# Four edits around TensorE's waits in a two-layer gated transformer kernel

## Chip, cores and metric

One Trainium2 chip, eight cores. Each core computes one of the eight batch elements by itself; the cores share nothing but the memory. The metric is the device time in microseconds of the slowest core, from one launch.

## The reference, cut to what matters

```
x = x + tanh(g_xattn[0]) * cross_attention_16_heads(layernorm(x), ctx, masks)     # "xattn", layer 0
x = x + tanh(g_ffn[0])   * mixture_attention(layernorm(x), 16 experts q,k,v,o)    # "ffn", layer 0
x = x + tanh(g_xattn[1]) * wkv_scan(w, u, layernorm(x), ctx)                      # layer 1
x = x + tanh(g_ffn[1])   * top1_of_8_experts(layernorm(x), W, b)                  # layer 1
```

x and ctx are 128 x 256 per core, float32. In layer 0 the layer norm is over the last axis: (x - m) / sqrt(v + eps). The first attention has 16 heads of 8 channels over 256 queries and 256 keys. In the mixture each of the 128 tokens has 16 expert weights w; q, k, v are sums over experts of w times a projection, and the output is the sum over experts of (w times attention output) times the expert's output matrix.

## The kernel before

The program is written out by hand: each of five engines has its own list of instructions, in order, and semaphores join them. TensorE (PE) is the engine with the most work; where float32 accuracy is needed at the fast matmul rate, an operand is split in a rounded high part ("hi", float32r) and the rest ("lo").

**Start.** SyncE (SP) issues the loads one after the other. VectorE (DVE) makes the mean and variance of x; GpSimd (POOL) makes the root rstd[] by a power (L390), then clears column starts, the second half of k_pad (L396, two fills), max_rows (L397) and v_pad, which lies in arena (L398), then two small strided fills that wait for L398. DVE meanwhile writes x_masked (L671), the normalised x, xn_masked[] (L673, done signalled on xn_ready), the low part of the query bias (aux_low, L661), x_centred (L675), and the first quad's keys: keys_stacked(0) (L643), first_keys (L638), queries_stacked(0) (L648).

The heads are done in four quads. For each quad PE projects keys and queries; ScalarE (ACT) copies the rounded part out of PSUM (key_hi L466, query_hi L478); DVE adds the low part (keys_stacked L643, queries_stacked L648). For quads 0 and 1 the keys are then spread over k_pad by ACT and DVE copies (key_copies, L473); for quads 2 and 3 by four DMAs (load_blocks, L345), which wait until all four quads are stacked and all of k_pad is clear. PE's scores_for_maxima(n), n = 0 to 15, makes head n's scores; DVE takes the maxima (L687). scores_for_maxima(4), the first of quad 1, waits for the ACT copies and the queries of quad 1. Between n = 4 and n = 5 PE has two small router matmuls that wait for DVE's sim_sq (L719); n = 5 is followed by project_values, whose bias matmuls have one row. keep_warm issues matmuls on ones whose result nobody reads.

**Expert weights.** Sixteen experts of 128 x 768 elements are loaded: six whole (w_f), ten through four raw slots. For each of the ten, ACT or DVE writes w_hi (expert_hi, L462), POOL writes w_lo = raw - w_hi (expert_lo, L408), and the slot's next load, issued by SP, waits for both. expert_lo(1) to expert_lo(4) also wait for max_ready of quads 0 to 3 on POOL.

**Output weights.** output_weights makes, for each of the 16 experts, a 128 x 128 tile of that expert's weight: the stationary side is column e of sel_r[], spread to 128 columns, the moving side wT[]. Both have 32 rows here (16 experts, hi and lo). It runs in two groups of eight matmuls, around the two fp32 matmuls on patT. The output projection (16 fp32 matmuls and then pairs in float32r) follows.

**Layer 1.** DVE takes x2 (L844), its statistics (L631 to L633), x2_centred (L849); POOL makes rstd3 (L390 again, the helper root); DVE then makes scale_diag (L852), on which PE's transposes, the scans and everything after them hang. POOL's last_lo pieces (L435, four of 128 x 512) prepare the last experts' weights, which PE needs some 15 us later. Three of them stand ahead of that root and one behind it.

Of the kernel before, what the change touches and what calls it, by code (L numbers as in the profile page):

```python
# [6 lines left out]
ACT = mybir.ActivationFunctionType  # L7
AX = mybir.AxisListType
F32 = mybir.dt.float32
F32R = mybir.dt.float32r  # L10
U32 = mybir.dt.uint32

P = 128
# [4 lines left out]
QUADS = NH // 4  # L18
NE = 16
# [27 lines left out]
SEL = slice(IOTA.stop, IOTA.stop + NE)  # L47
# [43 lines left out]
def flamingo_two_layers(nc, x, keys_in, ctxT, consts, wq_stack, aux, cols, rows, wqkv, wo, w1, b1, out):  # L91
    es = ExitStack()
    with es:
        def sb(name, shape, dt=F32):
            return es.enter_context(nc.sbuf_tensor(name, shape, dt))
# [7 lines left out]
        const_sb = sb("const_sb", [P, SEL.stop])  # L103
# [52 lines left out]
        xT_sq = sb("xT_sq", [P, CC, P])  # L156
        lg, gated, pos, fb, w_e = (sb(n, [P, NE]) for n in ("lg", "gated", "pos", "fb", "w_e"))
        w_out_scale, out_factor = sb("w_out_scale", [P, NE]), sb("out_factor", [P, 1])
        w_parts, wT = sb("w_parts", [P, 2 * NE], F32R), sb("wT", [2 * NE, P], F32R)
        sel_r = sb("sel_r", [2 * NE, NE], F32R)  # L160
        top8, topi_f, topi = sb("top8", [P, 8]), sb("topi_f", [P, 8]), sb("topi", [P, 8], U32)
        inact, ngmax, esum, ersum = (sb(n, [P, 1]) for n in ("inact", "ngmax", "esum", "ersum"))
        raw_slots = sb("raw_slots", [P, RAW_SLOTS * CC * QKV])
# [52 lines left out]
        bank = [es.enter_context(nc.psum_tensor(f"bank{i}", [P, 512], F32)) for i in range(8)]  # L216
# [14 lines left out]
        identr_ready = sem("identr_ready")  # L231
# [13 lines left out]
        wparts_act, wparts_lo, wT_mm, wT_ready = (sem(n) for n in ("wparts_act", "wparts_lo", "wT_mm", "wT_ready"))  # L245
# [133 lines left out]
        def _(eng):  # L379
            g = nc.gpsimd  # L380
# [11 lines left out]
            root(var_eps[:], (ve_ready, 1), rstd[:], rstd_ready)  # L392
            for column, value in ((o_ext[:, :, 0:1], NEG_START), (p_sum[:, 0:1], 0.0), (q_sum[:, 0:1], 0.0)):
                g.memset(column, value).then_inc(start_columns, 1)
            for quad in range(2, QUADS):
                g.memset(k_pad[:, quad].bitcast(F32), 0.0).then_inc(kpad_clear, 1)  # L396
            g.memset(max_rows[:].bitcast(F32), 0.0).then_inc(maxrows_clear, 1)  # L397
# [34 lines left out]
            def last_lo(piece):  # L432
                c, cols_ = piece // 2, slice(piece % 2 * 2 * T, (piece % 2 + 1) * 2 * T)
                eng.wait_ge(w1hi_ready, c + 1)
                g.tensor_tensor(w1_lo[:, c, cols_], w1_raw[:, c, cols_], w1_hi[:, c, cols_].bitcast(F32),  # L435
                                ALU.subtract).then_inc(w1lo_ready, 1)

            eng.wait_ge(walo_ready, 2)
            for piece in range(3):
                last_lo(piece)  # L440
            root(var_eps3[:], (ve3_ready, 1), rstd3[:], rstd3_ready)
            last_lo(3)

            eng.wait_ge(den_ready, 1)
            eng.wait_ge(sums_ready, 1)
# [8 lines left out]
        def _(act):  # L454
# [5 lines left out]
            def expert_hi(e):  # L460
                act.wait_ge(w_in[e % RAW_SLOTS], 16 * (e // RAW_SLOTS + 1))
                a.activation(w_hi[:, e], w_raw[e % RAW_SLOTS], ACT.Copy).then_inc(whi_act, 1)  # L462

            def key_hi(quad):
                act.wait_ge(k_mm, quad + 1)
                a.activation(hi_k[:, quad, :], bank[quad][:, 0:T], ACT.Copy).then_inc(hik_ready, 1)  # L466

            def key_copies(quad, heads):

                act.wait_ge(k_stacked, quad + 1)  # L470
                act.wait_ge(kpad_clear, quad + 1)
                for j in heads:
                    a.activation(k_pad[32 * j:32 * j + 32, quad, j, :], hi_k[32 * j:32 * j + 32, quad, :].bitcast(F32),  # L473
                                 ACT.Copy).then_inc(kblock_act, 1)
# [37 lines left out]
            key_hi(0)  # L512
            query_hi(0)
            key_copies(0, range(KEYS_BY_DVE, 4))
            key_hi(1)
            expert_hi(0)
            for quad in range(2, QUADS):
                key_hi(quad)
            key_copies(1, range(4))
            for quad in range(1, QUADS):  # L520
                query_hi(quad)
            act.wait_ge(ld_const, 16)
            a.activation(ident_r[:], ident, ACT.Copy).then_inc(identr_ready, 1)
            a.activation(sel_r[:], const_sb[0:2 * NE, SEL], ACT.Copy).then_inc(identr_ready, 1)
            act.wait_ge(ld_row, 16)
            act.wait_ge(tanh_done, 1)
            a.activation(tanh_x[:], row_sb[:, NE:NE + 2], ACT.Tanh).then_inc(tanh_done, 1)
            a.activation(tanh_f[:], row_sb[:, NE + 2:NE + 4], ACT.Tanh).then_inc(tanh_done, 1)
            a.activation(sgate[:], row_sb[:, 0:NE], ACT.Exp, scale=-1.0).then_inc(sg_exp, 1)
            for e in HI_BEFORE[1:]:  # L530
                expert_hi(e)
            padded_values()
            for c in range(CC):
# [32 lines left out]
            for e in HI_AFTER[3:]:  # L566
                expert_hi(e)
            act.wait_ge(wT_mm, 1)
            a.activation(wT[:], bank[7][0:2 * NE, 2 * P:3 * P], ACT.Copy).then_inc(wT_ready, 1)

            def output_hi(piece):
                first, last = WO_PIECES[piece]
# [50 lines left out]
        def _(eng):  # L623
# [231 lines left out]
            keysT = [bank[KEYS_BANKS[c]][:, 0:P] for c in range(CC)]  # L855
            eng.wait_ge(dve, d.n)
            eng.wait_ge(wfull_ready, CC)
            eng.wait_ge(start_columns, 3)
            for c in range(CC):
                eng.wait_ge(kn_T, c + 1)  # L860
                v.tensor_tensor_scan(o_ext[:, c, 1:P + 1], w_full[:, c, :], keysT[c], NEG_START, op0=ALU.add,  # L861
# [85 lines left out]
        def _(pe):  # L947
# [3 lines left out]
            def mm(out_, lhsT, rhs, start, stop):  # L951
                return nc.tensor.matmul(out_, lhsT, rhs, start=start, stop=stop)  # L952
# [283 lines left out]
            def output_weights(experts):  # L1236

                pe.wait_ge(identr_ready, 2)
                pe.wait_ge(wT_ready, 1)
                for e in experts:  # L1240
                    ps = bank[WOUT_BANKS[e // 4]]
                    if e % 4 == 0:
                        banks[WOUT_BANKS[e // 4]].take(pe, wa_ready, len(WA_GROUPS))
                    mm(ps[:, e % 4 * P:(e % 4 + 1) * P], sel_r[:, e:e + 1].to_broadcast([2 * NE, P]), wT[:], True, True
                       ).then_inc(wout_mm, 1)


# [236 lines left out]
```

## Time and profile before

| what | value |
|---|---|
| median of 3 runs | 97.18 us (96.98 to 98.2) |
| profiled execution, its own time | 98.49 us |
| its slowest core's span (first to last instruction) | 96.7 us (core 2; others 93.6 to 96.3) |
| busy: PE / DVE / ACT / POOL | 86.2 / 60.5 / 38.9 / 39.8 us |
| share of PE on the chain that ended last | 70% |
| DVE / ACT / POOL on that chain | 13% / 3% / 2% |

A busy time is a sum over instructions; PE's is high because the engine also runs matmuls that only keep it active. The profile gives, for each stretch, the TensorE clock that was granted, as a share of 2.4 GHz: 1.00 is 2.4 GHz, 0.50 is 1.2 GHz.

### The profile page before, as it was taken

The numbers are of one execution on the slowest core, as the hardware profiler recorded it, in microseconds if no ns is written. First come the engines' busy times: TensorE is split into PE (matmuls) and PEld (weight loads), VectorE is DVE, ScalarE is ACT, GpSimd is POOL, SyncE is SP. The second block draws the span as 40 slices with busy tenths as digits, with TensorE's granted clock in tenths as the row PEclk, the third lists the DMA queues.
The fourth block names the chain that finished last, engine by engine and source line by source line (L and its number), as shares of the span: only waits on it lengthen the run. The fifth ranks groups of instructions, "written<-read, shape, count | busy, mean of one in ns | idle before, by whom it ended". The sixth has DMA issues, their size and how long they took to land.

```text
span 96.7 us, 1550 instructions; the slowest of 8 cores (93.6 to 96.7 us)
## 1 busy us (share of the span) xinstructions
PE 86.2 (89%) x518; PEld 70.4 (73%) x518; DVE 60.5 (63%) x174; ACT 38.9 (40%) x93; POOL 39.8 (41%) x42
## 2 busy tenths in 40 slices
PE   5878982999999999999999999999997697899960
PEld 5655871889996648854787788888896696798750
DVE  2489697905998323249967338668007799759670
ACT  6501799752896865604601034518400060041100
POOL 7995070270563860972570000891964301420000
PEclk9999999555999999999999999985999999999997
DMA  2898997698974452999957700000000000000001
GB/s 63 124 277 250 300 273 252 188 184 252 292 223 125 150 144 57 267 314 308 340 208 192 215 27 7 0 0 0 0 0 0 0 0 10 0 0 0 0 0 54
DMA packets 8753, 12.31 MB, mean 127 GB/s; under 512 B 669, under 2 KB 7973, under 8 KB 8746
## 3 DMA queue, kind: packets, MB, share of 16 engines
q1 hardware_dynamic: 6666, 10.12, 38.4%
q10 hardware_dynamic: 2080, 2.10, 6.8%
q8 instruction: 4, 0.07, 0.3%
q14 instruction: 3, 0.02, 0.1%
HBM read 11.82 MB, written 0.13 MB: 124 GB/s over the span
## 4 chain that ended last, share of the span: by engine, by line
PE 70%; DVE 13%; DMA 4%; ACT 3%; issue 3%; POOL 2%; SPq 1%; DVEq 0%; POOLq 0%
PE bank L952 69%; DMA keys_sb<-in_keys_in 4%; DVE xn_masked L673 2%; ACT k_pad L473 2%; DVE hi_k L940 2%; DVE scale_diag L852 1%; ACT w_hi L462 1%; POOL probs L446 1%; POOL probs L450 1%; DVE o_ext L861 1%; DVE p_sum L881 1%; PE bank L1101 1%; DVE mx L687 1%; DVE q_sum L877 1%; POOL rstd L390 1%
## 5 line engine op out<-in xcount | busy, mean ns | idle before, releaser
L408 POOL TENSOR_TENSOR w_lo<-raw_slots,w_hi 128x768 fp32r<-128x768 f32 x10 | 18.3, 1840 | 21.7 <-DVE max_rows L697 9.3
L952 PE MATMUL bank<-ones 128*128 128x256 f32 x81 | 14.1, 325 | 2.2 <-DVE ones L651 1.2
L952 PEld LDWEIGHTS bank<-ones 128*128 128x128 f32 x81 | 12.4, 223 | 3.0 <-DVE ones L651 1.2
L687 DVE TENSOR_REDUCE mx<-bank 128x2 f32<-128x512 f32 x16 | 10.5, 686 | 3.6 <-PE bank L952 3.5
L488 ACT ACTIVATE probs<-bank 128x512 f32<-128x512 f32 x16 | 8.6, 605 | 2.5 <-PE bank L952 2.4
L952 PE MATMUL bank<-k_pad,q_stack 128*128 128x256 f32 x32 | 7.7, 326 | 1.6 <-DVE q_stack L648 1.3
L952 PE MATMUL bank<-w_f,xT_f 128*128 128x512 f32 (+1 forms) x24 | 8.6, 490 | 0.0
L952 PE MATMUL bank<-q_stack_max,k_pad 128*128 128x256 f32 x40 | 7.9, 294 | 0.0
L952 PE MATMUL bank<-w_hi,xT_hi 128*128 128x512 f32 (+1 forms) x24 | 7.7, 383 | 0.0
L806 DVE SCALAR_TENSOR_TENSOR qkv<-bank,w_e,qkv 128x256 f32<-128x256 f32 (+1 forms) x14 | 5.8, 412 | 2.9 <-PE bank L952 2.8
L952 PEld LDWEIGHTS bank<-k_pad,q_stack 128*128 128x128 f32 x32 | 5.6, 215 | 2.2 <-ACT k_pad L473 1.5
L952 PE MATMUL bank<-w_lo,xT_hi 128*128 128x512 f32 (+1 forms) x24 | 6.8, 347 | 0.0
L429 POOL TENSOR_TENSOR max_rows<-probs,q_stack 128x1024 fp32r<-128x1024 f32 x1 | 2.4, 2364 | 10.7 <-ACT q_stack L574 10.7
L462 ACT ACTIVATE w_hi<-raw_slots 128x768 fp32r<-128x768 f32 x8 | 6.4, 831 | 0.7 <-issue 0.7
L952 PEld LDWEIGHTS bank<-q_stack_max,k_pad 128*128 128x128 f32 x40 | 5.9, 190 | 1.0 <-ACT q_stack_max L482 0.4
L952 PE MATMUL bank<-w_hi,xT_lo 128*128 128x512 f32 (+1 forms) x24 | 6.3, 344 | 0.0
L435 POOL TENSOR_TENSOR w_lo<-raw_slots,w_hi 128x512 fp32r<-128x512 f32 x4 | 5.0, 1278 | 2.4 <-ACT w_hi L578 2.4
L952 PEld LDWEIGHTS bank<-w_f,xT_f 128*128 128x128 f32 x24 | 4.2, 191 | 2.5 <-issue 2.4
L806 DVE SCALAR_TENSOR_TENSOR qkv_odd<-bank,w_e,qkv_odd 128x256 f32<-128x256 f32 (+1 forms) x14 | 5.7, 407 | 0.0
L952 PEld LDWEIGHTS bank<-w_hi,xT_hi 128*128 128x128 f32 x24 | 4.4, 189 | 1.5 <-issue 0.8
L952 PE MATMUL bank<-probs,hi_k 128*128 128x256 f32 x16 | 5.4, 513 | 0.0
L952 PEld LDWEIGHTS bank<-w_lo,xT_hi 128*128 128x128 f32 x24 | 4.4, 188 | 0.6
(235 smaller groups left out, 173.5 us busy)
## 6 DMA issues: line engine op xcount, KB each, us to landing
raw_slots<-in_wqkv SPq DMA_DIRECT2D x10, 384.0 KB, 6.0
w_f<-in_wqkv SPq DMA_DIRECT2D x6, 384.0 KB, 8.1
probs<-in_wo ACTq DMA_DIRECT2D x2, 1024.0 KB, 12.8
arena<-in_w SPq DMA_DIRECT2D x1, 1024.0 KB, 11.7
raw_slots<-in_w SPq DMA_DIRECT2D x1, 1024.0 KB, 6.5
const_sb<-in_consts SPq DMA_DIRECT2D x1, 272.0 KB, 6.7
wq_sb<-in_wq_stack SPq DMA_DIRECT2D x1, 256.0 KB, 4.2
k_pad<-hi_k SPq DMA_DIRECT2D x4, 64.0 KB, 2.8
```

The source lines that it names most:

```text
L390: g.tensor_tensor(dst, ve, minus_half[0:ve.shape[0], 0:ve.shape[1]], ALU.pow).then_inc(done, 1)
L408: g.tensor_tensor(w_lo[:, e], w_raw[e % RAW_SLOTS], w_hi[:, e].bitcast(F32), ALU.subtract).then_inc(wlo_ready, 1)
L429: g.tensor_tensor(wo_lo[piece], wo_sb[:, first:last, :], wo_hi[piece].bitcast(F32), ALU.subtract).then_inc(wolo_ready, 1)
L435: g.tensor_tensor(w1_lo[:, c, cols_], w1_raw[:, c, cols_], w1_hi[:, c, cols_].bitcast(F32), ALU.subtract).then_inc(w1lo_ready, 1)
L462: a.activation(w_hi[:, e], w_raw[e % RAW_SLOTS], ACT.Copy).then_inc(whi_act, 1)
L473: a.activation(k_pad[32 * j:32 * j + 32, quad, j, :], hi_k[32 * j:32 * j + 32, quad, :].bitcast(F32), ACT.Copy).then_inc(kblock_act, 1)
L488: a.activation(probs[:, n % PROB_SLOTS], bank[prob_bank(n)][:].rearrange("p (c t) -> p c t", c=CC), ACT.Exp, scale=XATTN_SCALE).then_inc(e ...
L673: v.tensor_scalar(xn_masked[:], x_masked, rstd[:], None, ALU.mult).then_inc(xn_ready, 1)
L687: v.tensor_reduce(mx[:, :, n // 4, n % 4], bank[max_bank(n)][:].rearrange("p (c s) -> p c s", c=CC), axis=AX.X, op=ALU.max).then_inc(p1_re ...
L806: v.scalar_tensor_tensor(dst, src, w_e[:, e:e + 1], dst, ALU.mult, ALU.add).then_inc(read, 1)
L940: instruction = v.scalar_tensor_tensor(acc, src, weight, x2[:] if e == 0 else acc, ALU.mult, ALU.add)
L952: return nc.tensor.matmul(out_, lhsT, rhs, start=start, stop=stop)
```

## The change

1. POOL: after the column starts, wT[] (now 128 x 128) is cleared; then POOL waits for xn_ready before the clears of k_pad, max_rows and v_pad.
2. ACT: key_hi(1) to key_hi(3), then query_hi(1), then the four copies of quad 1; queries 2 and 3 follow. expert_hi(0), which stood between key_hi(1) and key_hi(2), goes behind the three small activations after them, ahead of expert_hi(1).
3. sel_r[] and wT[] have 128 rows: rows 32 to 127 are zero in both. The 16 matmuls are as many as before.
4. POOL: the fourth last_lo piece goes ahead of the root of rstd3.

```diff
-        w_parts, wT = sb("w_parts", [P, 2 * NE], F32R), sb("wT", [2 * NE, P], F32R)
-        sel_r = sb("sel_r", [2 * NE, NE], F32R)
+        w_parts, wT = sb("w_parts", [P, 2 * NE], F32R), sb("wT", [P, P], F32R)
+        sel_r = sb("sel_r", [P, NE], F32R)
...
                 g.memset(column, value).then_inc(start_columns, 1)
+            g.memset(wT[:].bitcast(F32), 0.0).then_inc(start_columns, 1)
+            eng.wait_ge(xn_ready, 1)
             for quad in range(2, QUADS):
                 g.memset(k_pad[:, quad].bitcast(F32), 0.0).then_inc(kpad_clear, 1)
...
-            for piece in range(3):
+            for piece in range(4):
                 last_lo(piece)
             root(var_eps3[:], (ve3_ready, 1), rstd3[:], rstd3_ready)
-            last_lo(3)
...
             key_copies(0, range(KEYS_BY_DVE, 4))
-            key_hi(1)
-            expert_hi(0)
+            for quad in range(1, QUADS):
+                key_hi(quad)
+            query_hi(1)
+            key_copies(1, range(4))
             for quad in range(2, QUADS):
-                key_hi(quad)
-            key_copies(1, range(4))
-            for quad in range(1, QUADS):
                 query_hi(quad)
...
-            a.activation(sel_r[:], const_sb[0:2 * NE, SEL], ACT.Copy).then_inc(identr_ready, 1)
+            a.activation(sel_r[:], const_sb[:, SEL], ACT.Copy).then_inc(identr_ready, 1)
...
-            for e in HI_BEFORE[1:]:
+            for e in HI_BEFORE:
                 expert_hi(e)
...
-            a.activation(wT[:], bank[7][0:2 * NE, 2 * P:3 * P], ACT.Copy).then_inc(wT_ready, 1)
+            act.wait_ge(start_columns, 4)
+            a.activation(wT[0:2 * NE, :], bank[7][0:2 * NE, 2 * P:3 * P], ACT.Copy).then_inc(wT_ready, 1)
...
-            eng.wait_ge(start_columns, 3)
+            eng.wait_ge(start_columns, 4)
...
-                    mm(ps[:, e % 4 * P:(e % 4 + 1) * P], sel_r[:, e:e + 1].to_broadcast([2 * NE, P]), wT[:], True, True
+                    mm(ps[:, e % 4 * P:(e % 4 + 1) * P], sel_r[:, e:e + 1].to_broadcast([P, P]), wT[:], True, True
```

## Rows read from the trace of the kernel before

**Rows 1.** Cores view: span of three cores and their mean granted clock.
```profile
core 0: 95.0 us, clock 0.964
...
core 2: 96.7 us, clock 0.940
...
core 4: 93.8 us, clock 0.982
```

**Rows 2.** Busy time by stretch, cores 0, 2, 4; PEclk is the granted clock.
```profile
core 0: us, PE busy (x) PEld busy (x) DVE busy (x) ACT busy (x) POOL busy (x), PEclk, DMA share, GB/s
...
17.00:25.00 8.00, 8.00 (x37) 7.31 (x38) 5.03 (x13) 4.26 (x12) 2.77 (x3) 0.57 0.90 223
...
65.00:69.00 4.00, 4.00 (x26) 3.69 (x24) 2.24 (x4) 3.12 (x4) 1.63 (x3) 1.00 0.00 0
...
core 2: us, PE busy (x) PEld busy (x) DVE busy (x) ACT busy (x) POOL busy (x), PEclk, DMA share, GB/s
...
65.00:69.00 4.00, 4.00 (x13) 3.22 (x13) 2.41 (x4) 3.12 (x4) 1.62 (x2) 0.62 0.00 0
...
core 4: us, PE busy (x) PEld busy (x) DVE busy (x) ACT busy (x) POOL busy (x), PEclk, DMA share, GB/s
...
17.00:25.00 8.00, 8.00 (x59) 7.37 (x60) 7.16 (x19) 6.90 (x18) 4.19 (x4) 1.00 0.84 216
57.00:61.00 4.00, 3.93 (x30) 3.45 (x28) 2.51 (x10) 1.93 (x3) 3.21 (x2) 1.00 0.02 4
61.00:65.00 4.00, 4.00 (x13) 3.19 (x12) 3.39 (x6) 2.47 (x4) 1.62 (x2) 0.57 0.00 0
```

**Rows 3.** Timeline of core 2, DVE, POOL and PE, 6.5 to 9.8 us (start, length).
```profile
6.50 0.95 POOL L397 MEMSET max_rows<- 128x1024 f32 x1
6.66 1.83 DVE L673 TENSOR_SCALAR xn_masked<-arena,rstd 128x256 f32<-128x256 f32 x1
7.39 0.95 POOL L398 MEMSET arena<- 128x1024 f32 x1
...
8.63 1.19 PE L952 MATMUL bank<-xn_masked,wq_sb 128*128 128x256 f32 x2 [0.39 <-DVE xn_masked L673]
...
9.07 0.33 DVE L675 TENSOR_SCALAR x_centred<-x_sb,mv 128x256 f32<-128x256 f32 x1
...
9.33 0.46 DVE L643 SCALAR_TENSOR_TENSOR hi_k<-hi_k,keys_sb,bank 128x256 fp32r<-128x256 f32 x1
```

**Rows 4.** Timeline of core 2, ACT, POOL and PE, 11 to 17 us.
```profile
11.77 0.84 ACT L462 ACTIVATE w_hi<-raw_slots 128x768 fp32r<-128x768 f32 x1
...
12.76 1.83 POOL L408 TENSOR_TENSOR w_lo<-raw_slots,w_hi 128x768 fp32r<-128x768 f32 x1 [4.18 <-ACT w_hi L462]
...
13.04 1.72 ACT L473 ACTIVATE k_pad<-hi_k 32x256 fp32r<-32x256 f32 x4
...
15.79 0.47 PE L952 MATMUL bank<-k_pad,q_stack 128*128 128x256 f32 x2 [1.35 <-DVE q_stack L648]
...
16.83 0.26 PE L952 MATMUL bank<-ones,sim_sq 128*16 128x1 f32 x4 [0.57 <-DVE sim_sq L719]
```

**Rows 5.** Timeline of core 4, PE's weight loads: the first group on sel_r.
```profile
58.34 0.96 PEld L952 LDWEIGHTS bank<-wT,sel_r 32*128 32x128 f32 x8
```

**Rows 6.** Timeline around the root of rstd3: core 0.
```profile
67.70 3.81 POOL L435 TENSOR_TENSOR w_lo<-raw_slots,w_hi 128x512 fp32r<-128x512 f32 x3 [2.37 <-ACT w_hi L578]
...
71.91 0.34 DVE L849 TENSOR_SCALAR probs<-x,mv 128x256 f32<-128x256 f32 x1
72.07 0.59 POOL L390 TENSOR_TENSOR rstd<-var_eps,minus_half 128x1 f32<-128x1 f32 x1 [0.56 <-DVE var_eps L633]
72.63 1.26 POOL L435 TENSOR_TENSOR w_lo<-raw_slots,w_hi 128x512 fp32r<-128x512 f32 x1
72.76 1.21 DVE L852 TENSOR_SCALAR scale_diag<-const_sb,rstd 128x128 f32<-128x128 f32 x1 [0.51 <-POOL rstd L390]
```

**Rows 7.** The same root in core 2's timeline.
```profile
73.92 0.59 POOL L390 TENSOR_TENSOR rstd<-var_eps,minus_half 128x1 f32<-128x1 f32 x1 [2.29 <-DVE var_eps L633]
```

## The prediction

> **What bounds the kernel now.** I read the cores view first: one program, yet spans from 93.8 to 96.7 us, and the shorter core has the higher mean clock [rows 1]. Then busy time by stretch. PE is busy without a break from 17 us to beyond 69 us in all three cores, so there every loss of clock is lost time. Two falls of the clock, from 2.4 to 1.2 GHz, make the spans. The first comes soon after 17 us: core 0 has 0.57 from 17 to 25, core 4 has 1.00, and starts 59 matmuls there instead of 37 [rows 2]. The second comes behind the output-weight matmuls: core 4 has 0.57 from 61 to 65, core 2 has 0.62 from 65 to 69, core 0 keeps 1.00 [rows 2]. So core 0 has the first fall alone, core 4 the second alone, core 2 both. The second takes 4 x (1 - 0.57) = 1.7 us, and indeed core 2 ends 96.7 - 95.0 = 1.7 behind core 0 [rows 1]. Without any fall a core would need 93.8 - 1.7 = 92.1 us; the first one costs 95.0 - 92.1 = 2.9.
>
> Then the timeline of the places that the diff touches. At the start DVE's xn_masked takes 1.83 us, while x_centred, the same kind of instruction on the same size, takes 0.33: it lies across two POOL clears, from inside the first to just behind the second, and isn't let in between them [rows 3]. Then, with ScalarE's copies, PE stands idle 1.35 us ahead of scores 4 and 0.57 us ahead of the router's sums at 16.83 [rows 4]. Near the end scale_diag (half of x_centred's elements) takes 1.21 us beside POOL's fourth subtraction [rows 6]. The chain of waits is PE for 70%.
>
> **Part 1, the clears wait.** It frees xn_masked: 1.83 - 0.33 = 1.5 us, so xn_ready comes at about 7.0 instead of 8.5. Queued behind POOL's new wait are the clears of k_pad, max_rows and v_pad. They now run from about 7.1, four at the pace of 7.39 - 6.50 = 0.89 us each [rows 3], to 10.7. But that is where DVE comes to x_centred, also a form that was held by a clear: before, it started 9.07 - 8.49 = 0.6 us behind xn_masked's end [rows 3], so now at about 7.6. If it is held in the same way it ends at 10.8 instead of 9.40, and keys_stacked(0) behind it starts at 10.8 instead of 9.33: 1.5 us won, 1.5 us lost further down. The bounds are 0 and +1.5 for the first keys; I take +1.5, since the row shows DVE kept out across the seam of two clears. The clear of wT is one eighth of a 0.89 us fill and lies in the time in which POOL now waits.
>
> The Trainium skill (SBUF — State Buffer, Who interferes with whom) says that the pair of ports goes to whichever instruction issues first, and that the other blocks until the first finishes. By that alone x_centred would get in at the first seam, near 8.0, and the first keys would be earlier than now; the row, with its seam passed over, speaks against this.
>
> **Part 2, ScalarE's order.** I follow the queues with every step as long as it is now. With the delay: keys_stacked(0) to 11.25, queries_stacked(0) to 12.1, scores 0 at about 12.2. ACT's two copies of quad 0 end at 12.15, the three key_hi at 13.1, query_hi(1) at 13.7, since query 1 is a matmul that follows scores 0; then the four copies of quad 1, 1.72 us [rows 4], to 15.4. On DVE the maxima of heads 0 and 1 and the stacking of quads 1 to 3 fill the time to 15.15, where queries_stacked(1) now finds its input (before it waited for ACT, behind the copies) and ends at 15.6. Scores 4 start at about 15.7, before at 15.79; sim_sq allows the router's sums at about 16.75, before 16.83 [rows 4]. So the reorder pays back the delay, and the sum for the start is -0.1 to 0: I take 0. If the copies' cover failed, it would be up to +1.5.
>
> expert_hi(0) later: w_lo(0), 1.83 us [rows 4], runs from about 17.6 to 19.4 instead of to 14.6. Behind it on SP hang the load of expert 4 and the loads queued after it, at most 4.8 us later; they feed a stage that starts past 40 us, so 0. On POOL it lies beside DVE's writing of the first maxima, which may be held to 19.4 (up to 1.1 us, hidden while PE runs at half clock). On ACT 0.84 us [rows 4] more stand ahead of the padded values and of query_with_max(0): in a core at half clock PE gets there later than ACT, so 0; in a core with full clock I charge it in full, 0.8.
>
> **The first fall.** It came after a stretch in which PE was idle for 1.92 of some 2.4 us in two pieces [rows 4]. After the change one part of this idle time lies earlier, ahead of scores 0, and what is left, about 0.5 before scores 4 and 0.6 before the router, is less. The one-row bias matmuls at 18 us stay. The falls come at another moment in each core, so I expect fewer cores to fall, not none, and the slowest of eight counts: 0 in the forecast, -2.9 + 0.8 = -2.1 at the other end.
>
> **Part 3, 128 rows.** Sixteen matmuls stay sixteen; a group of eight takes 0.96 us with 32 rows [rows 5], and columns don't change, so I add 0. Ahead of the second fall core 4's PE is busy 3.93 of 4.00 us [rows 2], so idleness isn't its reason; what is unusual in that stretch is that 16 matmuls fill only a quarter of the array's rows. I take it that full rows, zeros too, keep the clock: -1.7 in a core with the second fall, 0 in the others. Bounds 0 and -1.7.
>
> The Trainium skill (TensorE: Matmul & The Clock Gate, What's actually happening) says that the gate follows how busy the PE has been recently. Taken as the engine's busy time, that would leave the second fall as it is; the 3.93 of 4.00 ahead of it speaks against that reading.
>
> **Part 4, the last subtraction.** In core 2 POOL is idle for 2.29 us ahead of the root [rows 7]: a piece of 3.81 / 3 = 1.27 us [rows 6] fits, and scale_diag shrinks from 1.21 to about 0.25: -0.95. But that room is there because the second fall held PE back. In core 0, without it, the idle time is 0.56 us [rows 6]: the three pieces end at 71.5, the fourth at 72.7, so the root starts at 72.7 instead of 72.07, and x2_centred, which came at 71.91, is held until the root is through at 73.3. scale_diag then runs from 73.4 to 73.7, before to 73.97: -0.3. Once part 3 works every core is of this kind, so the two gains don't add up. Bounds +0.1 and -0.95; I take -0.3.
>
> **Sum.** Core 2: 96.7 - 1.7 (second fall) - 0.3 (tail) = 94.7. Core 0: 95.0 - 0.3 = 94.7. Around the span lie 98.49 - 96.7 = 1.8 us: 96.5 us. The profiled execution was slower than the median of the runs, 97.18, whose span would be 95.4: there probably no core had both falls. Against the median that is -0.7%; a measurement of this kernel can hardly tell 2% from no change.
>
> **Rivals.**
> A. The first fall goes too, in every core. For it: less idle time ahead of it. Against: the slowest of eight cores decides, and the bias matmuls stay. The clean core's 92.1 - 0.3 + 0.8 = 92.6, plus 1.8: 94.4 us.
> B. Slower: the clears hold x_centred, and the reorder doesn't pay it back, because DVE, which has no gap left from keys_stacked(0) on, becomes the bound. Price up to 1.5: 98.0 us. It decides from the point where queries_stacked(1) ends later than now, so that scores 4 start after 15.79. Against: my timeline has 0.1 us to spare, no more.
> C. Zero rows don't count, and the change doesn't do what part 3 says. Then a core with both falls has 96.7 - 0.95 = 95.7, plus 1.8: 97.5 us.
> D. DVE is let in between two clears, as the first finishes. x_centred ends near 8.2 and the start gains what PE's first query allows, the 0.39 us that PE is idle ahead of it [rows 3]: 96.1 us. The page on SBUF named above has this rule.
>
> **Chances.** Forecast 0.48, A 0.24, B 0.13, C 0.10, D 0.05. The likeliest case is 96.5. Range 94.4 to 98.0: it reaches from A to B. Faster by over 2% (under 95.2) is A and a little of the rest, 0.27; slower by over 2% (over 99.1) is B with the maxima's hold of 1.1 us on top, 0.06; the rest 0.67.
>
> **What would show it.** xn_masked near 0.35 us; x_centred at 2 to 3 us, with its end at the end of the clears; scores 4 within 0.2 us of 15.8. No core below 1.00 between the output weights and the root. POOL's fourth subtraction ahead of a root that starts 0.6 us later after var_eps3, with x2_centred stretched to more than 1 us. At least one core near 0.57 from 17 to 25 us. I am wrong if x_centred isn't held, if a fall stays behind the output weights, or if all cores keep full clock from 17 us on.

## The result and the profile after

The changed kernel takes 94.27 us (median of 6 runs, 93.37 to 95.71) against 97.69 us (96.95 to 98.47) for the kernel before beside it: ratio 0.959, 95% interval 0.950 to 0.968. It is faster by 4%. The ratios here and below leave out the slower executions, most of them with one die at a lower clock (by the medians of all, it is 3.5%), and a kernel without a ratio below had too few others. Forecast were 96.5 us and no change that can be measured, with a range from 94.4. Its profiled execution took 94.65 us.

The cores view (core, span, mean granted clock) answers [rows 1]: the spans are 89.3 to 92.9 us instead of 93.6 to 96.7, and three cores have full clock throughout.

```profile
core 0: 89.3 us, clock 1.000
...
core 2: 89.6 us, clock 1.000
...
core 5: 92.9 us, clock 0.960
...
core 7: 90.0 us, clock 1.000
```

Busy time by stretch of core 5, the slowest, answers [rows 2]. The last column but two is the granted clock. The first fall is there as in core 0 of before (0.57), the second isn't.

```profile
17.00:25.00 8.00, 8.00 (x41) 7.67 (x40) 5.98 (x12) 5.30 (x14) 5.31 (x4) 0.57 0.70 170
...
61.00:65.00 4.00, 3.97 (x23) 3.58 (x24) 2.87 (x6) 1.26 (x3) 2.98 (x2) 1.00 0.02 4
65.00:69.00 4.00, 4.00 (x31) 3.86 (x30) 0.97 (x2) 2.14 (x3) 2.66 (x3) 1.00 0.00 0
```

The start in core 5's timeline (start, length, engine, line) answers [rows 3]. The normalised x takes 0.35 us. x_centred comes 0.51 us behind the start of the first clear and is through at 8.34, 0.73 us later: it was let in between the two k_pad clears, which take 2.14 us instead of two times 0.9. The forecast had it held to 10.8.

```profile
6.68 0.35 DVE L674 TENSOR_SCALAR xn_masked<-arena,rstd 128x256 f32<-128x256 f32 x1
...
7.10 2.14 POOL L398 MEMSET k_pad<- 128x1024 f32 x2 [2.25 <-DVE xn_masked L674]
...
7.61 0.73 DVE L676 TENSOR_SCALAR x_centred<-x_sb,mv 128x256 f32<-128x256 f32 x1
...
8.73 0.48 DVE L644 SCALAR_TENSOR_TENSOR hi_k<-hi_k,keys_sb,bank 128x256 fp32r<-128x256 f32 x1 [0.39 <-ACT hi_k L467]
```

Further on in the same timeline, against [rows 4]: scores 4 at 14.29 instead of 15.79, the router's sums at 15.33 instead of 16.83. w_lo(0) starts 3.6 us later and holds DVE's first rounded maxima for 1.39 us, while PE has work.

```profile
14.29 0.47 PE L953 MATMUL bank<-k_pad,q_stack 128*128 128x256 f32 x2 [0.29 <-DVE q_stack L649]
...
15.33 0.25 PE L953 MATMUL bank<-ones,sim_sq 128*16 128x1 f32 x4 [0.57 <-DVE sim_sq L720]
...
16.33 1.81 POOL L410 TENSOR_TENSOR w_lo<-raw_slots,w_hi 128x768 fp32r<-128x768 f32 x1 [4.93 <-ACT w_hi L463]
...
16.79 1.39 DVE L694 CAST max_rows<-mx 128x8 fp32r<-128x8 f32 x1
```

The tail in core 0's timeline, against [rows 6]: the four pieces run through, x2_centred is held (1.11 us, before 0.34) and scale_diag isn't (0.29, before 1.21). From the start of var_eps to the end of scale_diag it is 1.98 us; before, in cores 0, 1 and 3, which don't have the second fall, 2.13.

```profile
62.81 5.04 POOL L437 TENSOR_TENSOR w_lo<-raw_slots,w_hi 128x512 fp32r<-128x512 f32 x4 [2.35 <-ACT w_hi L579]
...
66.82 0.15 DVE L634 TENSOR_SCALAR var_eps<-mv 128x1 f32<-128x1 f32 x1
66.89 1.11 DVE L850 TENSOR_SCALAR probs<-x,mv 128x256 f32<-128x256 f32 x1
67.81 0.60 POOL L390 TENSOR_TENSOR rstd<-var_eps,minus_half 128x1 f32<-128x1 f32 x1
68.51 0.29 DVE L853 TENSOR_SCALAR scale_diag<-const_sb,rstd 128x128 f32<-128x128 f32 x1 [0.51 <-POOL rstd L390]
```

The output weights, against [rows 5]: one group in core 5 with 128 rows, its weight loads (PEld) and its matmuls (PE), and then the matmuls of that group in core 4 of before, with 32 rows.

```profile
61.41 0.97 PEld L953 LDWEIGHTS bank<-wT,sel_r 128*128 128x128 f32 x8
61.44 1.09 PE L953 MATMUL bank<-wT,sel_r 128*128 128x128 f32 x8
```

```profile
58.34 1.10 PE L952 MATMUL bank<-wT,sel_r 32*128 32x128 f32 x8
```

In the mean of the eight profiled cores the span fell from 94.9 to 91.0 us. The router's sums come 2.0 us earlier (14.7 against 16.75). Behind them, an estimate that counts half of the time at 1.2 GHz up to 88 us as lost gives 3.2 us before and 1.3 now. So about half of the gain is the earlier start, and half is the falls that are gone.

### The profile page after: what moved, and what is told of

Its sections match the earlier page's. It is cut to its first block, busy times and chain, and to the rows that moved or that the text cites. A ratio compares the mean times of both kernels' runs of the same rounds, so it can differ in the third digit from the quotient of the medians.

```text
span 92.9 us, 1552 instructions; the slowest of 8 cores (89.3 to 92.9 us)
## 1 busy us (share of the span) xinstructions
PE 84.3 (91%) x518; PEld 69.8 (75%) x518; DVE 61.5 (66%) x174; ACT 39.1 (42%) x93; POOL 40.4 (44%) x43
## 4 chain that ended last, share of the span: by engine, by line
PE 63%; DVE 13%; POOL 8%; ACT 4%; DMA 4%; issue 3%; SPq 1%; DVEq 0%; POOLq 0%
PE bank L953 62%; POOL w_lo L437 5%; DMA keys_sb<-in_keys_in 4%; DVE mx L688 2%; DVE hi_k L941 2%; DVE hi_k L834 1%; DVE hi_k L644 1%; ACT k_pad L597 1%; ACT w_hi L579 1%; ACT k_pad L474 1%; POOL probs L447 1%; POOL probs L451 1%; DVE o_ext L862 1%; DVE p_sum L882 1%; ACT hi_k L467 1%
## 5 line engine op out<-in xcount | busy, mean ns | idle before, releaser
L953 PE MATMUL bank<-q_stack_max,k_pad 128*128 128x256 f32 x40 | 8.6, 315 | 0.0
L953 PEld LDWEIGHTS bank<-q_stack_max,k_pad 128*128 128x128 f32 x40 | 6.6, 210 | 1.1 <-ACT q_stack_max L483 0.4
L953 PEld LDWEIGHTS bank<-k_pad,q_stack 128*128 128x128 f32 x32 | 6.1, 233 | 0.9 <-ACT k_pad L474 0.5
L953 PEld LDWEIGHTS bank<-w_hi,xT_lo 128*128 128x128 f32 x24 | 4.2, 188 | 0.6
```

## The experiments

They ran in four sets, 1 to 4, 5 to 8, 9 to 12, 13 to 16, on three chips, each set with the kernel before beside it. A falling clock moves the slowest of eight cores at random, so beside the time I give the mean span of all cores of all runs as a difference to before's mean in the same set; cores whose mean clock was below 0.90 are left out in both (70 of 328 in the first set, whose times are the longer for them, and 11 of 888 later). Each mean span has a standard error of 0.12 to 0.28 us, so a difference in the table is good to about 0.5. "Sums" is the mean start of the router's sums in the profiled run's eight cores (before: 16.75). "Early" counts the cores whose clock fell between 14.5 and 26 us, "late" those between 57 and 70 us (before: 6 and 5 of 8; changed kernel: 4 and 0, sums 14.74). Before's median stands in the first row of each set.

| kernel | median, before's | ratio, interval | mean span | sums | early | late |
|---|---|---|---|---|---|---|
| e1_no_hold | 98.88, 102.32 | | -2.0 | 16.07 | 6 | 0 |
| e2_old_order | 99.97 | | -2.1 | 15.79 | 6 | 0 |
| e3_32_rows | 97.87 | 0.985, 0.956 to 1.014 | -2.8 | 15.10 | 3 | 3 |
| e4_old_tail | 96.28 | 0.971, 0.954 to 0.989 | -3.2 | 15.02 | 3 | 0 |
| e5_xc_first | 98.22, 99.53 | | -1.6 | 16.52 | 5 | 0 |
| e6_tail_wait | 94.84 | | -4.4 | 14.79 | 0 | 0 |
| e7_bias_rows | 96.83 | | -3.5 | 15.10 | 0 | 0 |
| e8_xc_late | 96.56 | | -2.8 | 15.49 | 4 | 0 |
| e9_again (changed kernel) | 96.44, 100.21 | 0.965, 0.952 to 0.978 | -3.3 | 15.21 | 5 | 0 |
| e10_rows_alone | 98.30 | 0.986, 0.978 to 0.994 | -1.2 | 16.88 | 6 | 0 |
| e11_tail_bias | 94.85 | 0.943, 0.928 to 0.957 | -4.5 | 15.25 | 0 | 0 |
| e12_clears_later | 96.17 | | -4.2 | 15.16 | 3 | 0 |
| e13_all | 96.23, 99.59 | 0.967, 0.958 to 0.976 | -4.4 | 15.18 | 0 | 0 |
| e14_before_all_rows | 95.73 | 0.965, 0.956 to 0.974 | -2.9 | 17.06 | 0 | 0 |
| e15_breaks | 99.37 | 0.992, 0.984 to 0.999 | -0.3 | 15.64 | 8 | 3 |
| e16_breaks_no_hold | 94.50 | 0.952, 0.943 to 0.960 | -4.7 | 14.47 | 0 | 0 |

The intervals of e9, e11, e13, e14 and e16 lie below 0.98. Those of e3, e4 and e10 reach beyond it, so a gain of 2% isn't settled for them, and e15 is the same as before within 2%.

### One part undone at a time

e1 takes out GpSimd's wait for xn_ready:

```diff
-            eng.wait_ge(xn_ready, 1)
```

> The changed kernel without its wait on xn_ready: the clears start at once, as before. Theory (the start pays through both parts): xn_masked is held again, about 1.8 us, scores 0 start near 11.2 and scores 4 near 14.4 us in every core (changed kernel: 13.1 in the cores whose clock is up early, 14.3 in the others), so 0.1 to 1.3 us by core, and in the slowest 0.5 us: 94.8 us. Rival 1 (the reorder alone makes the start): scores 4 as in the changed kernel, 94.3 us. Rival 2 (the wait is the main part): 95.7 us or more.

e2 restores ScalarE's order (key_hi(1), expert_hi(0), key_hi(2), key_hi(3), copies, queries).

> The changed kernel with ScalarE's old order, w_hi(0) between the key copies and the first copies of quad 1 ahead of query_hi(1). Theory (the reorder is the larger part of the start's gain): scores 4 start 1.2 us later than in the changed kernel, 95.5 us. Rival 1 (DVE is the bound of the start, and let in between the clears it is early enough): same as the changed kernel, 94.3 us. Rival 2 (later w_hi(0), w_lo(0) and the held write of the first maxima cost what the order wins): 94.3 us or less, with scores 4 later and scores 8 not.

e3 gives the tiles 32 rows again, in their declarations and in the matmul:

```diff
...
-sel_r[:, e:e + 1].to_broadcast([P, P]), wT[:]
+sel_r[:, e:e + 1].to_broadcast([2 * NE, P]), wT[:]
```

> The changed kernel with sel_r and wT at 32 rows. Theory (rows count for the clock, zeros too): in about half of the cores the clock is at 1.2 GHz for a few us behind the output weights, each such core is 1.7 us longer; the slowest core has both falls in some executions: 95.2 us in the median, with a wider spread. Rival (rows of zeros count for nothing, the second fall went by chance): no fall there in either, or in both, and 94.3 us.

e4 puts last_lo(3) behind the root again.

> The changed kernel with the fourth subtraction behind the root again. Theory (without the second fall only 0.15 us are won, since the root then waits for the fourth subtraction): from var_eps3 to the end of scale_diag 2.13 us instead of 1.98, 94.4 us. Rival (the whole hold of scale_diag is won, 0.95 us): 95.2 us.

The changed kernel itself wasn't in this set. Its mean span of 91.07 us, from its own runs, lies 3.5 below before's of this set; in e9 it is 3.25 below before's. Against the 3.5 e1 loses 1.5, e2 1.4, e3 0.7, e4 0.3; against the 3.25 each loses 0.25 less. So the hold and the order each earn more than a microsecond, the price of the rows is at the edge of the error, and that of the tail is within it. The four losses add up to 3.8 or 2.8: within the error of each the parts may well be independent, and neither of the two at the start eats up the other. In the traces the hold moves the router's sums by 0.9 to 1.3 us and the order by 0.6 to 1.05, by whether e9's sums or the changed kernel's are the yardstick. 32 rows bring the late fall back in 3 of 8 cores.

### Who is let in between two clears

In e5, without the hold, x_centred stands in the place of the normalised x, in the middle of the clears:

```diff
+            v.tensor_scalar(x_centred[:], x_sb[:], mv[:, 0:1], None, ALU.subtract).then_inc(xc_ready, 1)
             eng.wait_ge(rstd_ready, 1)
...
-            v.tensor_scalar(x_centred[:], x_sb[:], mv[:, 0:1], None, ALU.subtract).then_inc(xc_ready, 1)
```

> The changed kernel without its wait on xn_ready, and VectorE makes x_centred before xn_masked instead of after aux_low. Which of the two is kept out across the seams of the clears? Theory 1 (the time decides: whoever comes while the clears have run on without a break is kept out until they end): x_centred starts near 6.7 and takes 1.5 to 2 us, to 8.5, and xn_masked behind it 0.35 us. Theory 2 (the instruction decides: xn_masked is held across seams, x_centred isn't): x_centred takes 0.7 us, and xn_masked behind it is held to 8.5. Scores 0 near 11.2 to 12 us in both; mean span of a core as in the kernel without the wait, 92.5 us.

Timeline of e5, core 0: now x_centred passes over the seam at 7.56 and is held to the end of the run of clears, and the normalised x takes 0.34. It was so in 8 of 8 cores, 1.23 to 2.34 us: the same instruction that is let in after 0.73 us behind the wait is held here. So it isn't the instruction that decides but when it comes.

```profile
6.67 0.96 POOL L398 MEMSET max_rows<- 128x1024 f32 x1
6.68 1.98 DVE L672 TENSOR_SCALAR x_centred<-x_sb,mv 128x256 f32<-128x256 f32 x1
7.56 0.96 POOL L399 MEMSET arena<- 128x1024 f32 x1
...
8.58 0.34 DVE L674 TENSOR_SCALAR xn_masked<-arena,rstd 128x256 f32<-128x256 f32 x1
```

e8 keeps the hold and moves x_centred behind keys_stacked(1), so that the copy first_keys(0) is the first to meet the clears, later in their run.

> The changed kernel with x_centred behind keys_stacked(1) on VectorE. Theory (x_centred, held to the first seam, still costs 0.7 us ahead of the first keys): keys_stacked(0) starts at 7.3 instead of 8.0 in cores with the clock up early, scores 0 0.3 to 0.6 us earlier there, mean span 0.3 us less. Rival (the casts of first_keys wait for the next seam instead, and nothing is won): scores 0 as in the changed kernel, mean span 91.1 us.

Cores 0 and 2 of e8, whose copies come at the same point of the second clear, go different ways: 2.58 and 0.80 us. In three cores the copy was let in at the first seam, and so was each later one; in five it was held to the end. Nothing was won: the mean span is -2.8 where the changed kernel has -3.3 to -3.5.

```profile
7.09 1.85 POOL L398 MEMSET k_pad<- 128x1024 f32 x2 [2.18 <-DVE xn_masked L674]
...
8.27 2.58 DVE L639 CAST k_pad<-hi_k 32x256 fp32r<-32x256 f32 x1
```

```profile
6.80 1.84 POOL L398 MEMSET k_pad<- 128x1024 f32 x2 [1.93 <-DVE xn_masked L674]
...
7.98 0.80 DVE L639 CAST k_pad<-hi_k 32x256 fp32r<-32x256 f32 x1
8.58 1.10 POOL L399 MEMSET max_rows<- 128x1024 f32 x1
```

e15 is the kernel before with a wait of GpSimd on its own clear between two clears:

```diff
                 g.memset(k_pad[:, quad].bitcast(F32), 0.0).then_inc(kpad_clear, 1)
+                eng.wait_ge(kpad_clear, quad + 1)
             g.memset(max_rows[:].bitcast(F32), 0.0).then_inc(maxrows_clear, 1)
+            eng.wait_ge(maxrows_clear, 1)
```

> The kernel before, with one thing added: behind each of the two k_pad clears and of max_rows' GpSimd waits on that clear's own signal before it issues the next one. Theory 1, GpSimd's next clear is already in the queue for the port when the one before ends, and an instruction of VectorE that comes in the middle of a run isn't considered until the run ends: with a break xn_masked is let in at the next one, ends 0.15 us behind that clear's end and takes 0.35 to 1.2 us, 0.75 in the mean of eight cores, instead of 1.6 to 2.2. The first scores then come up to 1 us earlier in cores whose clock is up; router's sums 0 to 0.5 earlier (ScalarE's order still holds them). Theory 2, it is the form of xn_masked or its input that keeps it out, and the wait changes nothing: 1.6 to 2.3 us in eight cores.

Timeline of e15, core 7: the normalised x ends 0.16 us behind the end of max_rows' clear, x_centred 0.15 behind the next.

```profile
6.63 0.95 POOL L398 MEMSET max_rows<- 128x1024 f32 x1
...
7.03 0.71 DVE L675 TENSOR_SCALAR xn_masked<-arena,rstd 128x256 f32<-128x256 f32 x1
7.64 0.98 POOL L400 MEMSET arena<- 128x1024 f32 x1
...
8.31 0.46 DVE L677 TENSOR_SCALAR x_centred<-x_sb,mv 128x256 f32<-128x256 f32 x1
```

The normalised x takes 0.35 to 1.17 us in the eight cores (mean 0.70), against 1.6 to 2.2 before, and x_centred 0.46: that is what theory 1 forecast, though the runs show only when VectorE is let in, not what stands in GpSimd's queue. The router's sums come 1.1 us earlier, where 0 to 0.5 were expected. But the mean span gains only 0.3. Now all eight cores have the early fall, six of them for 6.8 us, where before 6 had it, four for 6.8. By the estimate above the clock takes 3.6 us instead of 3.2 (from 11 falls in each, few to go by), so it takes back some 0.4 of the 1.1; what is left over is within the table's error.

e16 has breaks in the changed kernel in place of the hold, with the tail and the bias rows told below.

> The changed kernel without GpSimd's wait for xn_ready, but with those breaks between the clears, and with the two other gains (fourth subtraction behind scale_diag, bias rows). If breaks let VectorE in: xn_masked takes 0.75 us in the mean, x_centred and the casts at most 1 us, router's sums at 14.8 to 15.2 as with the hold, mean span equal to that of the kernel with the hold, tail and bias rows (4.1 below the kernel before). If they don't: xn_masked 1.6 to 2.2 us, router's sums 1.3 us later, mean span 1.4 us more.

The normalised x takes 0.35 to 0.76 us, the sums come at 14.47, the earliest of all, and the mean span is -4.7, as in e11, which has the hold (-4.5). A break does what the hold does.

e12 waits for q_stacked instead of xn_ready, so that x_centred meets no clear at all; it has e6's tail.

> The changed kernel, with POOL's clears waiting until DVE has stacked the first queries (in place of xn_ready), and the fourth subtraction behind scale_diag. x_centred then meets no clear and takes 0.33 instead of 0.73 us; the clears run from about 9.7 to 13.5 us instead of 7.1 to 10.7. Theory 1, only SBUF-to-SBUF instructions that come while a clear runs are held, and what DVE does from 9.7 on (copies of first keys, then stacking and maxima from PSUM): the first scores come 0.3 to 0.4 us earlier, but first_keys(1) and later may be held up to 3.5 us if they miss the first seam, which gives all of it back and more. Expected if let in: mean span 90.0, time 93.2 us. Expected if held to the end of the clears: scores of heads 1 to 3 wait, mean span 92 or more, time 95 us.

x_centred takes 0.33 us, but first_keys(1) meets the first clear (1.13 us), and the sums are no earlier than in e9 beyond chance. With the tail's 0.76 us (below) taken off its -4.2, nothing is left of it against e9's -3.3.

### Which matmuls bring on the falls

e10 is the kernel before with part 3 alone.

> The kernel before with part 3 alone (128 rows in wT and sel_r), so part 3 is measured in the other direction, without the earlier start. Theory 1, the rows of the array in use keep the clock: no core falls between the output weights and the root (5 of 8 did before, each 3.4 us at half clock, 1.7 us lost); mean span of the undisturbed cores 0.7 to 1.0 below the kernel before's, and about 96.3 us as time (-1.3), as the slowest cores are those with both falls. Theory 2, the late fall hangs on when the stage comes (the later start of before), and the rows only moved something in time: falls stay in 3 or more cores, and the time is that of before. xn_masked stays 1.6 to 2.2 us, router's sums at 16.7.

No late fall in eight cores, where before had five; mean span -1.2. In core 1 of e10 the stretch from 65 to 69 us, behind the output weights at 63.0 to 65.8, has full clock.

```profile
65.00:69.00 4.00, 3.97 (x23) 3.49 (x22) 3.59 (x7) 1.98 (x4) 2.05 (x1) 1.00 0.01 4
```

e7 is the changed kernel with the two value-bias matmuls on 128 rows: a tile bv_rows, cleared by GpSimd, whose first row ScalarE fills.

```diff
...
-mm(ps[:, c * P:(c + 1) * P], ones[0:1, 0:P], aux_sb[0:1, AUX_BV], False, True)
+mm(ps[:, c * P:(c + 1) * P], ones[:, 0:P], bv_rows[:], False, True)
```

> The changed kernel with the one-row bias matmuls of the values made with 128 rows: the bias row is copied into a cleared 128 x 128 tile, and the stationary side is all of ones. Theory (rows count for the clock in the first fall too): the stay at 1.2 GHz after 17 us is 3.4 us and no longer 6.8, in fewer cores than the 4 of 8 of the profiled run; mean span of a core 0.4 to 0.8 us less, time 93.3 us. Rival (idle time alone makes the first fall): stays of 6.8 us as before, mean span 91.1, and the added clear and copy cost up to 0.2 us.

It had no early fall, but neither had e6 in the same set, so e7 by itself told nothing. e11 repeats it with e6's tail, next to the unaltered changed kernel, e9.

> The changed kernel once more, unaltered, on the same chip as the three next to it, so that their spans have a yardstick. 94.3 us and a mean span of the undisturbed cores of 91.1 us, 3.5 less than the kernel before. Its profile: x_centred let in at the first seam in all eight cores (0.73 us), no fall of the clock between the output weights and the root, router's sums at 14.7 us in the mean of the cores, an early fall in 3 to 5 of eight cores. If the parts' prices (1.4 hold, 1.4 order, 0.7 rows, 0.3 tail) came only from comparing kernels of different sessions, this control would miss 91.1 by more than 0.4.

> The changed kernel, with POOL's fourth subtraction behind scale_diag (it waits for it) and with the two value-bias matmuls on 128 rows (zeros below the first) instead of one row. The tail: var_eps3 to the end of scale_diag 1.2 us instead of 2.0, 0.75 less in the span. The bias rows: theory 1, the one-row matmuls at 18 us bring on the early fall: no core of eight falls between 15 and 25 us, and the mean span of undisturbed cores is another 0.5 to 1.0 less, 89.3 to 89.8, as time 92.5 us. Theory 2, idle time ahead of that stretch brings it on: 3 to 4 cores fall as in the changed kernel, mean span 90.3, time 93.5 us.

e9 gives -3.3 where the first set gave -3.5: the whole of the change holds on another chip (its parts weren't taken out there again). It has five early falls and e11 none. Over all runs, 24 of e9's 56 cores have a mean clock under 0.96, and none of e11's 48; it is 2 of 32 in e7 and 16 of 48 in e6. A mean doesn't say when the clock fell, but it makes it likely that e6's other executions weren't as free of falls as its profiled one. e11 is 1.3 us below e9, of which 0.76 is the tail: what the bias rows earn in the changed kernel is 0.5 us or less, within the error.

e14 puts 128 rows in both places of the kernel before and leaves the start as it was.

> The kernel before with 128 rows in both places: output weights (part 3) and value-bias matmuls. Start, order and tail are those of before. Theory 1, rows in use decide both falls: no core falls between 15 and 25 us nor between 60 and 66 us, though the router's sums come at 16.8 as before; mean span of the undisturbed cores 2.0 to 2.5 below the kernel before (it was 0.9 below with part 3 alone). Theory 2, the idle time ahead of the router brings on the early fall: 5 or more of eight cores fall at 16 to 20 us, and the mean span is 0.9 below, as with part 3 alone.

Core 1 of e14, which starts 67 matmuls from 17 to 25 us where core 0 of before started 37 [rows 2]:

```profile
17.00:25.00 8.00, 7.91 (x67) 7.74 (x68) 7.84 (x20) 7.38 (x18) 4.60 (x4) 1.00 0.87 231
57.00:61.00 4.00, 4.00 (x24) 3.57 (x22) 2.75 (x10) 2.27 (x3) 1.81 (x1) 0.81 0.01 4
61.00:65.00 4.00, 3.97 (x25) 3.51 (x24) 2.71 (x7) 1.08 (x3) 2.89 (x2) 0.98 0.00 0
```

No fall in either place in eight cores, although the sums come at 17.06 and PE waits ahead of them as in the kernel before. PE's waits from 11 to 17.2 us (in total, times, longest), core 0 of before, which then fell, and core 1 of e14, which didn't:

```profile
PE bank L952 <- DVE q_stack L648: 1.2, 1, 1.2
PE bank L952 <- DVE sim_sq L719: 0.6, 1, 0.6
```

```profile
PE bank L958 <- DVE q_stack L654: 1.1, 1, 1.1
PE bank L958 <- DVE sim_sq L725: 0.6, 1, 0.6
```

So for a fall like core 0's, which began 0.6 us behind the first one-row matmul, idle time ahead isn't enough. Mean span -2.9, more than the 2.0 to 2.5 expected, and 1.7 more than e10's. Over all profiled cores the late fall came in 11 of 24 with 32 rows and in 0 of 120 with 128; each of the 11 began between 0.1 us ahead of the end of the output-weight matmuls and 0.7 behind it. The early one came in 59 of 104 with one-row bias matmuls and in 0 of 40 with 128 rows. All these matmuls multiply zeros in the added rows.

The early falls are of two kinds, though. In 46 of the 59 cores the clock falls 0.5 to 2.1 us behind the start of the first one-row matmul. In the other 13 it falls 0.3 to 1.6 us ahead of it, so one-row matmuls can't have brought it on. Core 2 of before is one of them: its clock is down in the whole stretch from 17 us on, two matmuls take 0.79 us already at 17.02, and the first one-row matmul starts at 18.17.

```profile
15.00:17.00 2.00, 0.64 (x6) 0.47 (x6) 1.79 (x5) 1.98 (x9) 0.00 (x0) 0.97 0.73 227
17.00:19.00 2.00, 2.00 (x11) 1.54 (x8) 1.97 (x6) 1.65 (x3) 0.26 (x1) 0.50 0.66 170
```

```profile
17.02 0.79 PE L952 MATMUL bank<-k_pad,q_stack 128*128 128x256 f32 x2
...
18.17 0.79 PE L952 MATMUL bank<-probs,ones 1*128 1x128 f32 x2
```

The 13 are two cores of before, four of e2, one of e10 and six of e15: all in kernels with ScalarE's old order, and in each of them PE waits 0.9 to 1.35 us ahead of scores 4. In the 104 cores with the new order that wait is at most 0.56 us, and no fall lies ahead of the one-row matmuls. That fits idle time as the reason for this kind, and the new order as what ended it, but no experiment varies the wait alone. e14 doesn't decide it: in the 13 cores the clock had been up since 10.2 us or earlier, in e14's only since 11.9 or later.

### The tail and the best version

e6 lets the fourth piece wait for scale_diag:

```diff
-            for piece in range(4):
+            for piece in range(3):
                 last_lo(piece)
             root(var_eps3[:], (ve3_ready, 1), rstd3[:], rstd3_ready)
+            eng.wait_ge(diag3_ready, 1)
+            last_lo(3)
```

> The changed kernel, but the fourth subtraction stands behind the root and waits until scale_diag is made. Theory (in the changed kernel the root waits for the fourth subtraction and x2_centred is held by it): from var_eps3 to the end of scale_diag 1.2 us instead of 1.98, every core 0.75 us shorter: mean span of a core 90.3 instead of 91.1, time 93.5 us. Rival (the subtraction now holds what comes after scale_diag, the scans and the differences): less than 0.3 us won.

Timeline of e6, core 0: nothing is held, and from the start of var_eps to the end of scale_diag it is 1.22 us, against 1.98 in the changed kernel: 0.76 us won. The mean span is 0.8 below e7's, which differs from the changed kernel by the bias rows alone.

```profile
68.67 0.15 DVE L636 TENSOR_SCALAR var_eps<-mv 128x1 f32<-128x1 f32 x1
68.75 0.34 DVE L852 TENSOR_SCALAR probs<-x,mv 128x256 f32<-128x256 f32 x1
68.91 0.58 POOL L390 TENSOR_TENSOR rstd<-var_eps,minus_half 128x1 f32<-128x1 f32 x1 [0.45 <-DVE var_eps L636]
69.60 0.29 DVE L855 TENSOR_SCALAR scale_diag<-const_sb,rstd 128x128 f32<-128x128 f32 x1 [0.51 <-POOL rstd L390]
```

e13 puts all of it together: clears behind the first queries, tail, bias rows.

> The changed kernel with all that earned something: clears behind the first queries, fourth subtraction behind scale_diag, value-bias matmuls on 128 rows. If the clears' 0.2 us at scores 4 and the bias rows' add up: no early fall in eight cores, mean span of the undisturbed cores 1.4 to 1.6 below the changed kernel's (it was 2.8 to 3.5 below the kernel before), so 4.5 to 5 below the kernel before; time some 5.5% below before. If the clears' later place only moves the wait: the same as with the clears where the change put them, 4.1 below.

It has the mean span of e11, so the later clears add nothing. The best are e11 and e16 (ratios 0.943 and 0.952): both beat the kernel before, and e11 beat the changed kernel of its own set by 1.3 us in the mean span (94.85 against 96.44 us). What holds up their slowest cores is another thing. In e11's profiled run core 6 took 94.2 us at a clock of 0.974; in its timeline ScalarE's queue takes 4.05 us to issue two loads (1.05 to 1.13 in four cores, 2.04 to 2.98 in the other three), so xT_f comes late and PE stands idle for 2.03 us, up to 38.81. At 40.0 us its clock falls for 3.4 us, at a place where no other profiled core of any kernel has a fall.

```profile
32.88 4.05 ACTq L551 DMA_DIRECT2D probs<-in_wo  x2
...
38.46 0.26 ACT L555 ACTIVATE xT_f<-bank 128x128 f32<-128x128 f32 x1
```

## Why the prediction was wrong, step by step

**The failed step** is in part 1: "If it is held in the same way it ends at 10.8 instead of 9.40 ... I take +1.5, since the row shows DVE kept out across the seam of two clears." It ended at 8.34. The row that I took for a rule showed an instruction that came in the middle of a run of clears. Behind a wait of GpSimd the next clear opens a run, and x_centred, which comes during that first clear, was let in at its end in 64 of the 64 cores of the changed kernel, e2, e3, e4, e6, e7, e9 and e11. Rival D had the mechanism, with 0.05. The time that came out, 94.65 us, is close to rival A's 94.4 by chance: A's mechanism, no first fall in any core, didn't happen.

**The size of D** was wrong as well: 0.4 us, from PE's idle time ahead of its first query. The sums came 1.5 us earlier in the slowest core (2.0 in the mean). With the delay gone, the order's gain of about 1 us, which I had spent on paying the delay back, was there in full. I had called the bounds of the first keys 0 and +1.5, with nothing below zero, although the instruction ahead had just become 1.5 us shorter.

**The first fall** stayed in the slowest core, as forecast (0.57 from 17 to 25 us), in four cores instead of six. For the changed kernel's four the reason given, idle time, isn't enough: they fall behind the first one-row matmul, and with 128 rows there no core fell, in e14 with PE's waits as before. The sentence that the one-row matmuls stay was the better hint. For core 2 of before, from whose rows the reason was read, idle time isn't refuted: its fall lies ahead of them. The fall cost 2.4 us rather than 2.9: from the router's sums to the end core 5 takes 77.5 and core 0, which has full clock, 75.1.

**Part 3** was right: falls of 3.4 us at half clock gone, 0 us added. The 0.96 us that it read as a group of eight matmuls is the time of their weight loads [rows 5]; these take 0.97 with 128 rows, and the matmuls themselves 1.09 instead of 1.10. **Part 4** went as told, x2_centred held to the end of the root's wait, but won 0.15 us, not 0.3. **w_lo(0) later** cost nothing that the runs show; it did hold the maxima, under cover. The 0.8 us charged for expert_hi(0) in a core with full clock has no run of its own: no experiment moves it alone.

**The sum** for the slowest core was 95.0 - 0.3 = 94.7. Measured: 92.9. Of the 1.8 between, 1.5 is the start and 0.5 the cheaper fall, less 0.15 at the tail. Around the span lie 94.65 - 92.9 = 1.75 us, as before.

The Trainium skill (SBUF — State Buffer, Who interferes with whom) says that an instruction which finds the port pair taken waits until the other one finishes. Where GpSimd waits between its clears, e15 and e16 agree with it within 0.15 to 0.2 us, and so do the 64 cores in which VectorE came during the first clear behind a wait. In the middle of an unbroken run the traces differ: 40 instructions of 40 in before, e1, e5, e10 and e14 waited through one or two more clears, and so did 5 of 8 in e8. There the measurement decides.

What decides in the middle of an unbroken run, as between cores 0 and 2 of e8, stays open. No run has VectorE come during the first clear of a run without a wait of GpSimd right ahead of it, so it is open too whether the first place in the run is enough without the wait; the wait alone isn't, as e8 shows, which has it. And it is open why the early fall missed all eight profiled cores of e6, which has one-row matmuls. In e15, where it met all eight, PE's wait ahead of scores 4 was 1.34 us or more in each, and six of the falls lie ahead of the one-row matmuls.

## What to carry to other kernels

When a row shows one engine kept out by another, ask where in the other's run it came before making it a rule, and bound the new case below nothing too. A wait of GpSimd ahead of or between its fills is a way to let VectorE in, worth 1.2 to 1.5 us here. Look for small matmuls on few rows before each fall of the clock: in the kernel before, zero rows up to 128 cost 0.01 us per eight weight loads and were worth 2.9 us in the mean span. But compare the moment of the fall with the start of those matmuls: what comes behind a fall didn't cause it. And count the falls when an earlier start pays less than it should, as in e15, where 1.1 us of start were worth 0.3.

## What the hardware showed beyond expectation

The granted clock is not always one of its two levels over a stretch: in the profiled runs of the last three sets it stood at 0.81 from some point between 44.0 and 49.2 us on, for 15 us on one die and 4 to 9 on the other, in every kernel (above, 57 to 61 us in e14's core 1); in those of the first set and of the changed kernel itself it didn't. The Trainium skill (TensorE: Matmul & The Clock Gate, Seeing it yourself) tells of a limit at 13/16 of the clock for a whole die once three of its cores run dense matmuls; 0.81 is that figure. It is in all kernels of those sets, where by the share of clock that is missing it takes 2.0 to 2.3 us in the mean of the profiled cores, so it raises their times but hardly the differences.
